# A third weight part of 64 rows, staged as 128 rows of half the columns and moved to its place by transfers inside SBUF

## The diff under test

The last 64 rows are now loaded as 128 rows of 384 columns: columns 0 to 383 in partitions 0 to 63, columns 384 to 767 in partitions 64 to 127, once and not twice. ScalarE rounds them into `w_stage[:, e % 2, 0]`, VectorE puts the rest into `w_stage[:, e % 2, 1]`, each over 128 partitions and 384 columns. Four transfers of 64 rows of 384 columns then bring the parts to their places in `ew`. The copies of 64 rows by GpSimd and ScalarE are gone. Part 0 of a split is now this staging, part 1 the high and low part of rows 0 to 127. ScalarE waits, before it stages expert e, for the four transfers of expert e - 2. The transfers of experts 4 to 7 stand in SyncE's order after eight row loads.

```diff
             def load(e):
-                sp.dma_start(w_raw[e][:, W_L:W_2], expert_w[e][:, 0:2 * F]).then_inc(w_landed[e], 16)
+                sp.dma_start(w_raw[e][:, W_L:W_M + F // 2], expert_w[e][:, 0:F + F // 2]).then_inc(w_landed[e], 16)
...
+            def move_rows(e):
+
+                sp.wait_ge(w_split, 3 * e + 1)
+                for part, rows in ((0, slice(64, 128)), (1, slice(0, 64))):
+                    for half in range(2):
+                        sp.dma_start(ew[rows, e, W_M + F // 2 * half:W_M + F // 2 * (half + 1)].bitcast(F32),
+                                     w_stage[64 * half:64 * (half + 1), e % 2, part, :].bitcast(F32)).then_inc(w_moved[e], 16)
...
+            move_rows(0)
+            move_rows(1)
 
             sp.wait_ge(o_turned, 4)
             sp.wait_ge(y_done, T)
             for e in range(2, E):
                 load(e)
+            move_rows(2)
+            move_rows(3)
...
             for b in range(FIRST, NB):
+                if b == FIRST + HELD:
+                    for e in range(4, E):
+                        move_rows(e)
...
-            def round_rows(e):
-
-                pool.wait_ge(w_landed[e], 32)
-                nc.gpsimd.tensor_copy(ew[64:128, e, W_M:W_2], w_raw[e][64:128, W_M:W_2]).then_inc(w_rows, 1)
...
             def high(e, part):
 
                 if part == 0:
+                    if e > 1:
+                        act.wait_ge(w_moved[e - 2], 64)
+                    nc.scalar.copy(w_stage[:, e % 2, 0, :], w_raw[e][:, W_M:W_M + F // 2]).then_inc(w_high, 1)
+                elif part == 1:
                     nc.scalar.copy(ew[:, e, W_H:W_L], w_raw[e][:, W_L:W_M]).then_inc(w_high, 1)
-                elif part == 1:
-                    if e > 1:
-                        act.wait_ge(w_split, 3 * e - 4)
-                    nc.scalar.copy(w_round[:, e % 2, :], w_raw[e][0:64, W_M:W_2]).then_inc(w_high, 1)
...
-            def act_rows(e):
-
-                nc.scalar.copy(ew[64:128, e, W_M:W_2], w_raw[e][64:128, W_M:W_2]).then_inc(own_rows, 1)
-
             split_expert(2, (0, 1, 2))
-            act_rows(2)
-            split_expert(3, (0, 1))
-            act_rows(3)
+            split_expert(3, (0, 1, 2))
             take_high(0)
             gelu(0)
             take_high(1)
-            split_expert(3, (2,))
-            WEIGHTS = {0: ((4, 0), (4, 1)), 1: ((4, 2), (5, 0), (5, 1)), 2: ((5, 2), (6, 0)), 3: ((6, 1), (6, 2)), 4: ((6, 3),),
-                       5: ((7, 0), (7, 1)), 6: ((7, 2), (7, 3))}
+            WEIGHTS = {0: ((4, 0), (4, 1), (4, 2)), 1: ((5, 0), (5, 1)), 2: ((5, 2), (6, 0)), 3: ((6, 1), (6, 2)),
+                       5: ((7, 0), (7, 1)), 6: ((7, 2),)}
...
                     pe.wait_ge(w_split, 3 * e + 2)
-                    if e in (0, 1, 4, 5):
-                        pe.wait_ge(w_rows, {0: 1, 1: 2, 4: 3, 5: 4}[e])
-                    else:
-                        pe.wait_ge(own_rows, {2: 1, 3: 2, 6: 3, 7: 4}[e])
+                    pe.wait_ge(w_moved[e], 64)
...
                 if part == 0:
-                    nc.vector.tensor_tensor(ew[:, e, W_L:W_M], w_raw[e][:, W_L:W_M], ew[:, e, W_H:W_L].bitcast(F32),
+                    nc.vector.tensor_tensor(w_stage[:, e % 2, 1, :], w_raw[e][:, W_M:W_M + F // 2], w_stage[:, e % 2, 0, :].bitcast(F32),
                                             ALU.subtract).then_inc(w_split, 1)
                 elif part == 1:
-                    nc.vector.tensor_tensor(ew[0:64, e, W_M:W_2], w_raw[e][0:64, W_M:W_2], w_round[:, e % 2, :].bitcast(F32),
+                    nc.vector.tensor_tensor(ew[:, e, W_L:W_M], w_raw[e][:, W_L:W_M], ew[:, e, W_H:W_L].bitcast(F32),
                                             ALU.subtract).then_inc(w_split, 1)
```

More of the change, by code:

```diff
@@ L131, in vit_tower @@
         with ExitStack() as splitting:
-            w_round = splitting.enter_context(nc.sbuf_tensor("w_round", [64, 2, F], F32R))
+            w_stage = splitting.enter_context(nc.sbuf_tensor("w_stage", [128, 2, 2, F // 2], F32R))
         spread = sb("spread", [128, 2, T, 128], F32R)
@@ L253, in vit_tower @@
         w_split = sem("w_split")
-        w_rows = sem("w_rows")
-        own_rows = sem("own_rows")
+        w_moved = [sem(f"w_moved{e}") for e in range(E)]
         slots_cleared = sem("slots_cleared")
@@ L378, in load @@
             def load(e):
-                sp.dma_start(w_raw[e][:, W_L:W_2], expert_w[e][:, 0:2 * F]).then_inc(w_landed[e], 16)
+                sp.dma_start(w_raw[e][:, W_L:W_M + F // 2], expert_w[e][:, 0:F + F // 2]).then_inc(w_landed[e], 16)
                 sp.dma_start(w2_raw[e][:, :, 1, :],
-                             expert_w[e][:, 2 * F:].rearrange("p (j d) -> p j d", d=D)).then_inc(w_landed[e], 16)
+                             expert_w[e][:, F + F // 2:].rearrange("p (j d) -> p j d", d=D)).then_inc(w_landed[e], 16)
+            def move_rows(e):
[4 more added lines that the diff above has]
+                                     w_stage[64 * half:64 * (half + 1), e % 2, part, :].bitcast(F32)).then_inc(w_moved[e], 16)
             load(0)
@@ L451, in _ @@
             pool.wait_ge(prefix_ready, 1)
-            round_rows(0)
-            round_rows(1)
-            pool.wait_ge(w_rows, 2)
             for t in range(T + 1):
@@ L478, in _ @@
             pool.wait_ge(scattered, 16 * 2 * T)
-            for e in range(4, 6):
-                round_rows(e)
-            pool.wait_ge(w_rows, 4)
             pool.wait_ge(sums_cleared, 32)
@@ L690, in _ @@
                 for e, part in WEIGHTS.get(b, ()):
-                    if part == 3:
-                        act_rows(e)
-                    else:
-                        split_expert(e, (part,))
+                    split_expert(e, (part,))
                 if b + 2 == FIRST:
@@ L1397, in make_spread @@
                 if k == 0:
-                    dve.wait_ge(w_split, 3 * E)
+                    for e in (E - 2, E - 1):
+                        dve.wait_ge(w_moved[e], 64)
                 link(nc.vector.tensor_copy(token[:, k:k + 1], held_rows[:, b % HELD, P_ROW:P_PROB].bitcast(I32)))
@@ L1537 @@
     w2 = np.asarray(L0_ffn_w2).reshape(E, FC, 128, D).transpose(0, 2, 1, 3)
-    expert_w = np.concatenate([np.concatenate([w1[:, :128], np.concatenate([w1[:, 128:], w1[:, 128:]], axis=1)], axis=2).reshape(E, 128, -1),
+    expert_w = np.concatenate([w1[:, :128], np.concatenate([w1[:, 128:, 0:F // 2], w1[:, 128:, F // 2:]], axis=1),
                                w2.reshape(E, 128, FC * D)], axis=2)
```

## The program it belongs to

```python
def mlp(w1e, w2e):                      # w1e 192 x 768, w2e 768 x 192
    return jax.nn.gelu(toks @ w1e) @ w2e
ys = jax.vmap(mlp)(w1, w2)
gate = (weight_flat * valid.astype(weight_flat.dtype)).astype(toks.dtype)
res = ys[expert_flat, jnp.arange(cap)] * gate[:, None]
out = jnp.zeros((N, D), dtype=inputs.dtype).at[token_idx].add(res)
```

## Baseline

| | |
|---|---|
| median of 3 runs | 174.54 us (173.03 to 176.42) |
| profiled execution | 172.68 us, span 170.8 us |
| TensorE busy | 156.1 us, 91% of the span |
| VectorE busy | 120.8 us, 71% |
| ScalarE busy | 99.3 us, 58% |
| GpSimd busy | 70.3 us, 41% |
| granted TensorE clock, 0 to 160 us | 1.00 |
| load of an expert, first part | 768 KB |

### Profiler output for the unedited kernel

The page is one execution under the profiler, slowest core; times in us unless marked ns, Lnnn a source line. Parts: engine busy times, 40 slices in busy tenths (PEclk is TensorE's granted clock), DMA queues, the critical chain, the costliest instruction groups (busy, mean ns, idle before and its releaser), DMA issues. The chain is left out here.

```text
span 170.8 us, 3560 instructions
## 1 busy us (share of the span) xinstructions
PE 156.1 (91%) x1221; PEld 146.3 (86%) x1221; DVE 120.8 (71%) x324; ACT 99.3 (58%) x207; POOL 70.3 (41%) x72
## 2 busy tenths in 40 slices
PE   7989999999999999997989879999999999999560
PEld 7768777899999998886989878989999999999460
DVE  1037589794676799899869999977696555555843
ACT  3061268998771235698296987777755555554310
POOL 8104216940000145116875799985333333333000
PEclk9999999999999999999999999999999999999995
DMA  5999997000000008999992534214343321225403
GB/s 181 268 373 387 399 409 252 0 0 6 2 4 0 4 0 260 380 379 371 383 330 64 121 78 49 19 10 51 68 66 49 51 22 17 28 23 127 118 4 107
DMA packets 17859, 23.31 MB, mean 137 GB/s; under 512 B 1786, under 2 KB 15498, under 8 KB 17810
## 3 DMA queue, kind: packets, MB, share of 16 engines
q1 hardware_dynamic: 15234, 20.66, 36.4%
q0 software_dynamic: 2608, 2.43, 10.0%
HBM read 20.20 MB, written 5.74 MB: 152 GB/s over the span
## 5 line engine op out<-in xcount | busy, mean ns | idle before, releaser
L1012 PE MATMUL featP<-ew,xs 128*128 (+1 forms) x170 | 33.9, 345 | 0.9 <-issue 0.9
L1036 PE MATMUL tokP<-ew,hh 128*128 (+1 forms) x102 | 30.4, 360 | 1.7 <-DVE hl L1422 1.4
L1012 PEld LDWEIGHTS featP<-ew,xs 128*128 128x128 f32 x170 | 28.9, 188 | 1.1 <-issue 1.1
L428 POOL TENSOR_TENSOR rstd<-ve,mhalf 128x1 f32<-128x1 f32 x15 | 9.0, 600 | 43.0 <-DVE ve L1098 43.0
L1038 PE MATMUL tokP<-ew,hl 128*128 (+1 forms) x102 | 25.6, 251 | 0.0
L637 ACT ACTIVATE act_full<-featP 128x768 f32<-128x768 f32 x17 | 13.8, 813 | 15.8 <-PE featP L1012 15.8
L1036 PEld LDWEIGHTS tokP<-ew,hh 128*128 128x128 f32 x102 | 19.1, 188 | 3.7 <-issue 3.7
L1038 PEld LDWEIGHTS tokP<-ew,hl 128*128 128x128 f32 x102 | 19.4, 191 | 0.0
L1422 DVE TENSOR_TENSOR hl<-turnP,hh 128x384 fp32r<-128x384 f32 x34 | 17.3, 550 | 1.6 <-ACT hh L645 1.6
L1429 DVE SCALAR_TENSOR_TENSOR y<-tokP,slot_gate,y_low 128x192 f32<-128x192 f32 x13 | 5.4, 418 | 17.2 <-ACT y_low L654 15.1
L496 POOL DMA_INDIRECT even_sum<-y,held_rows x6 | 9.3, 1558 | 14.2 <-DVE y L1429 13.9
(11 more groups left out here) (218 smaller groups left out, 372.6 us busy)
## 6 DMA issues: line engine op xcount, KB each, us to landing
w_raw<-expert_w SPq DMA_DIRECT2D x8, 768.0 KB, 11.2
w_raw<-expert_w SPq DMA_DIRECT2D x8, 576.0 KB, 11.3
slots<-empty_w SPq DMA_DIRECT2D x1, 1708.5 KB, 15.2
x_sb<-xT SPq DMA_DIRECT2D x4, 384.0 KB, 7.5
held_rows<-slots SPq DMA_DIRECT2D x13, 100.5 KB, 2.2
embed_sb<-embed_w SPq DMA_DIRECT2D x2, 288.0 KB, 3.6
even_sum<-empty_w SPq DMA_DIRECT2D x1, 540.0 KB, 13.0
odd_sum<-empty_w SPq DMA_DIRECT2D x1, 540.0 KB, 13.8
```

Source lines behind the costliest of these rows:

```text
L1012: mm = pe.matmul(featP[:, 1, half, 0:F // 2], xs[:, q % 2, g, c], up_cols(b, part + F // 2 * half), start=(k == 0), stop=(k == len(terms) ...
L1036: pe.matmul(tokP[:, b % 2, 0:2 * D], hh[:, c], down_cols(b, j, 2), start=(j == 0), stop=(j == FC - 1), skip_group_check=True)
```

## Expected

The prediction took TensorE to pace the block loop, with block 4's first product decisive: 3.1 us later there, less 0.5 us gained in blocks 0 to 3, gives +2.6 us; forecast 177.0 us, range 173.3 to 180.0.

## Measured

New time over old: 1.015, so slower.

The changed kernel takes 175.44 us (median of 4 runs, 175.0 to 175.88); the kernel before, run beside it, 174.6 us. The ratio is 1.015, with a 95% interval of 1.0102 to 1.0197: slower by 1.5%. The ratio leaves out disturbed runs, which the median of the kernel before contains; that is why the two medians lie only 0.84 us apart, closer together than the ratio says. The profiled execution took 175.88 us, with a span of 174.1 us; that of the kernel before took 172.68 us, so the two profiles are a little further apart than the ratio.

The account below looks back on a forecast made before the run.

Parts of the forecast that it names:

- Landing of the transfers: Expert 4's transfers, behind eight row loads: four issues end at 100.2 us, landing at 102.2 to 102.8 us.
- Block 4's start: TensorE's first product of block 4: 102.5 plus 0.48, 0.6 and 0.95 gives about 104.5 us, 3.1 us later.
- A gain of 0.5 us in blocks 0 to 3: Earlier rounding of the third matrix part and two fewer ScalarE copies bring these blocks forward by about 0.5 us.
- The good one: Transfers land within 1.5 us, lighter ScalarE moves all blocks forward; wait under 1 us, 173.5 us; no separate chance given.
- The bad one: Expert 2's transfers queue behind the last loads and stall block 2 as well; near 180 us, no separate chance given.
- Later blocks have little slack to recover it: Blocks after block 4: little of its 3.1 us delay would be made up.
- The sum: Whole kernel: block 4's 3.1 us delay less 0.5 us gained ahead, +2.6 us.
- The central mechanism: Expert 4's late transfers hold ScalarE's copy for expert 6, ahead of block 4's row copy; block 4 3.1 us later.

Follow-up runs that it names:

- second profile of the changed kernel: The changed kernel, unaltered, run again on another chip beside the kernel with fifteen added products; 176.3 us, ratio 1.0186 with the kernel before.

## Looking back

### Why the prediction was right, and which of its terms were not

The forecast was 177.0 us with a range of 173.3 to 180.0 us, that is 2.5 us and 1.4% over 174.54 us; measured were 175.44 us and a ratio of 1.015. On another chip the same kernel took 176.3 us where the one before took 174.13 us, ratio 1.019 (1.013 to 1.024).

**The main cause.** SyncE issues expert 4's four transfers only after eight row loads, and ScalarE has to see them landed before it may stage expert 6, a copy that stands ahead of block 4's row copies. So TensorE starts block 4 at 104.59 us and not at 101.39 us. With these four transfers issued after two row loads, and nothing else changed in the program, block 4 started at 101.93 us and the ratio with the kernel before was 0.990 (0.982 to 0.997) in place of 1.015, 172.12 us. With their issue as late as in the changed kernel, but ScalarE's staging copy of expert 6 moved one block back, it started at 102.48 us and the ratio was 1.001 (0.997 to 1.006), 173.27 us. So the place of the four transfers is behind the whole loss, and the wait that it puts on ScalarE is behind most of it.

**Landing of the transfers: right, by errors that met.** The prediction had four issues at 0.43 us, as for row loads, ending at 100.2 us, and then a landing of 2.0 to 2.6 us, together 102.2 to 102.8 us. In the run an issue took 0.47 us once and then 0.60 us, and the landing of 2.2 us counts from the start of an issue, so that only three issues stand before the last transfer's own. That one began at 100.16 us; with 2.2 us it landed at about 102.4 us, and ScalarE went on at 102.45 us. An issue too cheap and one issue too many cancelled out. The Trainium skill, page "DMA: Bandwidth & Descriptors", section "Anatomy of one DMA — SWDGE (gpsimd) path", gives some 2.0 us of fixed time to a transfer on GpSimd's path; here on SyncE's queue 96 KB took 2.2 us in the median.

**Block 4's start: right.** 104.5 us was predicted, 104.59 us measured. From ScalarE's staging copy at 102.45 us it was 0.42 us to the first row copy, 0.58 us for the two row copies and 0.90 us for VectorE's share, each a little less than forecast (0.48, 0.6 and 0.95 us), and then 0.24 us until TensorE's first product, a term that the sum didn't have (in the kernel before it was 0.21 us).

**A gain of 0.5 us in blocks 0 to 3: wrong.** Block 2 did come earlier (90.43 us for 90.69 us), but block 3 started at 96.33 us for 94.98 us, 1.35 us later, of which 0.41 us was there at block 0. ScalarE first waited 1.23 us for expert 2's transfers, which landed only at about 90.27 us, and then had three copies instead of two ahead of the copies of block 1's hidden values. The waits and the order hid the lighter work. It cost nothing in the end, since block 4 waited for other transfers: with the third copy put back to the next block's turn, block 3 came 0.5 us earlier against block 0, block 4 still started at 104.90 us, and the kernel took 176.38 us, ratio 1.016.

**The two ways out of the forecast.** The good one wanted the transfers to land within 1.5 us; the shortest landing in the changed kernel was 2.1 us. The bad one, expert 2's transfers queueing and a stall of block 2, came about in small. In the second profile of the changed kernel the last of them took 5.1 us to land, ScalarE waited for it, and TensorE waited 0.26 us ahead of block 2.

**The clock: a term that was left out.** After 3.49 us of idle TensorE the granted clock was 0.50, and block 4's products took 3.30 us and not 2.01 us (2.55 us in the second profile of the changed kernel). With fifteen idle products in the stall the clock stayed at 1.00, and from block 4 to block 11 it was 30.98 us instead of 31.82 us in the changed kernel on the same chip: 0.84 us. The totals of those two kernels, 176.69 and 176.3 us, don't show that gain. In the profile with the products block 4 started 1.41 us later, as the last of expert 4's transfers took 3.6 us to land, and the last blocks ran at a lower clock. What the clock costs in the median is therefore not settled.

**"Later blocks have little slack to recover it": right in the sum, not in the reason.** From block 4 to 11 the kernel before took 31.78 us and the changed one 31.86 us, so nothing of the stall came back. But without the fall of the clock the stretch is shorter: 31.26 us with the four transfers issued early, 31.05 us with expert 6 staged later, 30.98 us with the fifteen products. So 0.5 to 0.8 us did come back, about as much as the clock took. Whether that is the lighter work of ScalarE, VectorE and GpSimd, or only that these engines caught up while TensorE waited, is not shown: the stretch is shorter the later block 4 started (101.93, 102.48 and 105.42 us), which the second would give as well.

**The sum.** By the traces, block 4 is 3.20 us later, of which 0.41 us was there at block 0; from block 4 to 11 two terms of about 0.8 us, the clock and what was recovered, cancel; so block 11 starts 3.28 us later and the span ends 3.3 us later. The prediction had +3.1 us and -0.5 us. The central mechanism and its size were right; the gain ahead of it didn't exist, and two terms behind it of opposite sign were missed. The two profiles are 3.3 us apart where the sum said 2.6 us; that the forecast of 1.4% lies so near the ratio of 1.015 is partly luck.

### What to carry to other kernels

A transfer that replaces a copy has three prices: its issue (here 0.60 us each, four per expert), its landing (2.2 us), and its place in the issuing engine's order. Here changing the place alone was enough, as the ratios of 1.015 and 0.990 show for two orders of the same work. When a buffer is reused, ask on which engine the wait for its release stands, and what that engine has queued behind it; the wait that cost most was not that of the product that needs the data but that of a staging copy for expert 6, which is needed first by block 7. Work taken off an engine that isn't the bottleneck need not show: ScalarE was busy for 5.8 us less and GpSimd for 9.9 us less, and the kernel was slower.

### What the runs showed that was not expected

- Issuing a transfer inside SBUF of 64 rows by 384 columns took SyncE 0.60 us, a row load of 128 rows by 201 columns from `slots` 0.43 us (medians). The longest between 95 and 106 us were 1.85 us and 1.51 us, in the profiles with fifteen and with thirty added products; without them it was at most 0.87 us.
- A wait of 3.49 us on TensorE (3.07 us in the second profile of the changed kernel) was followed by a granted clock of 0.50 during the next block. One of 1.51 us in the variant with the later staging copy was not. While TensorE was idle, from 102 to 104 us, the clock was still granted at 1.00.
- In some executions the clock fell under the last blocks' work as well. After block 11 five profiles took 37.6 to 37.7 us and two took 39.0 and 39.2 us; those two had 0.66 granted between 165 and 170 us. (The profile with thirty products, of an execution 3 us above its median, took 40.2 us there, with 0.60 granted.) TensorE had been busy for the same 1.10 us from 162 to 165 us in the profile with fifteen products and in the first of the changed kernel, which kept 1.00. With the fifteen products:

```profile
165.00:170.00 5.00, 3.84 (x17) 3.57 (x16) 1.24 (x3) 0.58 (x2) 0.00 (x0) 0.66 0.00 0
```

and the changed kernel beside it:

```profile
165.00:170.00 5.00, 3.05 (x22) 2.66 (x21) 2.54 (x6) 0.77 (x2) 0.00 (x0) 1.00 0.02 3
```

Some 1.5 us between two single executions can thus come from there. What decides between the two wasn't tried.
